# First adj tile loaded on its own ahead of the upper x tiles in a two-layer hypergraph kernel

**Profiler page.** One profiled execution on the slowest core, in us unless ns is written; L12 is line 12 of the kernel. 1 busy time (PEld: TensorE's weight loads), 2 busy tenths in 40 slices (PEclk: granted clock), 3 DMA queues, 4 the chain that ended last, 5 costly groups with the idle time before them and its releaser, 6 DMA issues.

```text
span 622.8 us, 12309 instructions
## 1 busy us (share of the span) xinstructions
PE 615.0 (99%) x4818; PEld 464.7 (75%) x4818; DVE 516.0 (83%) x1141; ACT 360.8 (58%) x752; POOL 125.4 (20%) x144
## 2 busy tenths in 40 slices
PE   8999999999999999999999999999999999999897
PEld 4657587788577876688676886868858688577786
DVE  6799879878998899889898879998898989758532
ACT  4556663783468656585565844778446783436420
POOL 0105439320131303112050120504004030000000
PEclk9999999999999999999999999999999999999999
DMA  8971890199111970129600595108920183001801
GB/s 340 311 220 35 170 336 37 35 170 338 68 35 43 240 328 2 35 73 254 284 18 18 96 284 230 35 0 192 329 89 36 35 188 51 1 1 29 175 1 68
DMA packets 113450, 81.41 MB, mean 131 GB/s; under 512 B 102129, under 2 KB 102769, under 8 KB 108401
## 3 DMA queue, kind: packets, MB, share of 16 engines
q1 hardware_dynamic: 113392, 80.64, 46.5%
HBM read 47.07 MB, written 8.39 MB: 89 GB/s over the span
## 4 chain that ended last, share of the span: by engine, by line
PE 96%; DMA 2%; DVE 1%; SPq 0%; issue 0%; ACT 0%
PE acc L766 18%; PE acc L731 16%; PE acc L688 13%; PE acc L712 13%; PE acc L646 12%; PE acc L615 8%; PE acc L617 8%; PE acc L598 2%; PE acc L748 2%; PE acc L635 2%; DMA adj_in<-adj 1%; PE acc L552 1%; PE acc L554 1%; DMA z<-z_split_ring 1%; PE acc L577 0%; PE acc L563 0%
## 5 line engine op out<-in xcount | busy, mean ns | idle before, releaser
L766 PE MATMUL acc<-edge_means,incidence_t 128*128 128x256 f16 x1024 | 113.1, 273 | 0.0
L766 PEld LDWEIGHTS acc<-edge_means,incidence_t 128*128 128x128 fp8e4 x1024 | 100.2, 98 | 13.1
L731 PE MATMUL acc<-xw_split,incidence 128*128 128x256 f16 x896 | 99.0, 273 | 0.0
L615 PE MATMUL acc<-h_split,incidence 128*128 128x257 f16 x448 | 98.6, 273 | 0.0
L617 PE MATMUL acc<-h_split,incidence 128*128 128x256 f16 x448 | 98.6, 273 | 0.0
L731 PEld LDWEIGHTS acc<-xw_split,incidence 128*128 128x128 fp8e4 x896 | 87.6, 98 | 11.6 <-DVE xw_split L1365 0.2
L803 ACT ACTIVATE edge_means<-acc,edge_inverse 128x256 f16<-128x256 f32 (+1 forms) x128 | 53.7, 471 | 62.5 <-PE acc L731 32.7
L712 PE MATMUL acc<-w_split,z 128*128 128x256 f16 x768 | 85.4, 273 | 1.8 <-DMA z<-z_split_ring 1.8
L688 PE MATMUL acc<-w_split,pt_split 128*128 128x512 f16 x384 | 84.2, 379 | 0.0
L712 PEld LDWEIGHTS acc<-w_split,z 128*128 128x128 f16 x768 | 75.0, 98 | 11.1 <-issue 2.1
L481 POOL TENSOR_TENSOR x_in<-x_in,h_ring 128x256 f32<-128x256 f32 x48 | 46.1, 985 | 155.5 <-ACT h_ring L822 155.5
(11 more groups left out here) (126 smaller groups left out, 832.8 us busy)
## 6 DMA issues: line engine op xcount, KB each, us to landing
adj_in<-adj SPq DMA_DIRECT2D x32, 1024.0 KB, 9.7
out<-residual SPq DMA_DIRECT2D x32, 256.0 KB, 2.6
x_in<-x SPq DMA_DIRECT2D x7, 1024.0 KB, 5.6
edge_weights<-adj SPq DMA_DIRECT2D x7, 512.0 KB, 3.7
x_in<-x SPq DMA_DIRECT2D x2, 512.0 KB, 4.6
z<-w1t SPq DMA_DIRECT2D x1, 512.0 KB, 12.7
xw_split<-w2t SPq DMA_DIRECT2D x1, 512.0 KB, 13.6
incidence_t<-incidence SPq DMA_TRANSPOSE x32, 3.5
```

The source lines that it names most:

```text
L615: nc.tensor.matmul(acc[:, 0:ONE + 1], edges(b, ct, et), h0[:, ct, 0:ONE + 1], start=(ct == 0), stop=False)
L731: last = nc.tensor.matmul(acc[:, 0:DOUT], edges(b, ct, et), xw[:, ct, part, :], start=(ct == 0 and part == HI), stop=(ct == T - 1 and part ...
L766: last = nc.tensor.matmul(acc[:, 0:DOUT], nodes(b, ct, et), edge[:, et, part, :], start=(et == 0 and part == HI), stop=(et == T - 1 and pa ...
```

**Timings so far.**

| what | value |
|---|---|
| time, median of 3 runs | 625.28 us (625.06 to 625.3) |
| profiled execution, its own time | 624.59 us |
| its span | 622.8 us |
| TensorE (PE) busy | 615.0 us, 99% of the span |
| VectorE (DVE) busy | 516.0 us, 83% |
| ScalarE (ACT) busy | 360.8 us, 58% |
| granted TensorE clock, mean | 0.999 of full speed |
| the two x halves, issue and time to landing | 0.72 + 4.0 us, 1.18 + 5.2 us |
| first quarter of adj, issue and time to landing | 1.65 + 7.3 us |

**Task.**

```python
# x: [8, 1024, 256] f32, adj: [8, 1024, 1024] f32, W1: [512, 256], W2: [256, 512]
def conv(x, adj, W, b):
    H = (adj != 0).astype(x.dtype)                 # incidence: nodes x edges
    w = adj.reshape(N, -1)[:, :C]                  # first row of adj
    Dn = inv(einsum('nce,ne->nc', H, w))
    Be = inv(H.sum(axis=1))
    m = Be[:, :, None] * einsum('nce,nch->neh', H, x @ W.T)
    return Dn[:, :, None] * einsum('nce,neh->nch', H, m) + b

h = maximum(layernorm(x), 0)
g = layer_norm(relu(conv(h, adj, W1, b1)), gamma, beta)
out = x + conv(g, adj, W2, b2) + h
```

**Change tried.** The first adj tile gets a load and a semaphore of its own, issued between the two x halves; the second tile is a load of its own behind the upper x half; the other three quarters stay as they are, and there is one load more in all. On VectorE, the inverse root of the lower x tiles comes right behind their variance, then incidence tile 0, then the statistic of x tile 4, then the low half of the first h0 tile; the statistics of tiles 5, 6 and 7 follow. The last group of filler matmuls has two instead of three.

```diff
-    BUSY = (8, 6, 5, 4, 3)
+    BUSY = (8, 6, 5, 4, 2)
...
+        adj_first = sem("adj_first")
...
             sp.dma_start(x_in[:, 0, 0:T // 2, :], x_rows[:, 0:T // 2, :]).then_inc(x_first, 16)
+            sp.dma_start(adj_in[:, 0:1, :], rows(adj, b0)[:, 0:1, :]).then_inc(adj_first, 16)
             sp.dma_start(x_in[:, 0, T // 2:T, :], x_rows[:, T // 2:T, :]).then_inc(x_loaded, 16)
-            for q in range(QUARTERS):
+            sp.dma_start(adj_in[:, 1:2, :], rows(adj, b0)[:, 1:2, :]).then_inc(adj_loaded[0], 16)
+            for q in range(1, QUARTERS):
                 load_adj(b0, q)
...
-                dve.wait_ge(adj_loaded[ct // QT], b.count(16, 16))
+                if isinstance(b.loop, int) and b.offset == 0 and ct == 0:
+                    dve.wait_ge(adj_first, 16)
+                else:
+                    dve.wait_ge(adj_loaded[ct // QT], b.count(16, 16))
...
             variance(x_ln, x_mv, x_stat, x_half, b0, X_STEPS, lower)
+            inverse_root(x_ln, x_mv, x_half, b0, X_STEPS, 1.0, lower)
+            incidence_tile(b0, 0)
             dve.wait_ge(x_loaded, 16)
             x_stat_tile(4)
-            inverse_root(x_ln, x_mv, x_half, b0, X_STEPS, 1.0, lower)
+            first_lo(0, first_hi, first_h0)
             x_stat_tile(5)
-            incidence_tile(b0, 0)
-            first_lo(0, first_hi, first_h0)
             x_stat_tile(6)
             x_stat_tile(7)
             incidence_tile(b0, 1)
```

**Forecast.** TensorE was taken to bound the kernel, busy 615.0 of 622.8 us. A start 0.5 us earlier, less a new wait of 0.25, left 0.25: 625.28 - 0.25 = 625.0 us, range 624.4 to 625.6.

**After the run.** About level: a run takes 0.20% more time than it did.

The changed kernel takes 625.47 us (median of 14 runs, 624.07 to 626.31) where the kernel before, timed beside it, takes 624.39 us (14 runs, 623.07 to 625.3). The ratio is 1.0020, 95% interval 1.0012 to 1.0028: slower by 1.25 us by this ratio (the two medians lie 1.08 apart), where 0.25 us faster was forecast. The earlier median of the kernel before, 625.28, came from three runs that all lie at the upper end of the 14.

The account below looks back on a forecast made before the run.

Parts of the forecast that it names:

- TensorE starts near 9.7, 0.5 us earlier: Opening, stage A of batch 0: incidence tile 0 no longer waits for adj, so TensorE starts near 9.7 instead of 10.19.
- The new wait at tile 1: Stage A, batch 0: tile 1 wanted at 11.45, TensorE goes on near 11.7; a wait of 0.25 us, leaving 0.25 gained.
- ahead, enough for tile 2: Stage A, batch 0, after tile 1: VectorE runs only 0.07 us ahead, enough for tile 2 at 13.46.
- Even 0.25 may vanish: Stage B also waits for transposed incidence, whose trigger hardly moves, so the remaining 0.25 us gain may be lost.
- The clock: Start of stage A: one filler fewer drops TensorE from 2.4 to 1.2 GHz, giving 628.5 us; given little weight.

**Why the prediction was wrong.**

It forecast 0.25 us less and 91% for a change within 0.2%; measured are 1.25 us more, 0.20%. The main cause is the one load more in the queue ahead of the small loads of gamma and beta, not TensorE's start, which did not move (10.19 in both). With that load alone, VectorE's order and the fillers as before, the median was already 0.72 us above the kernel before, of 1.08 with the whole change. In the two profiles of the kernels before and after, the next batch's stage A starts 1.41 us later, in two parts.

- In stage C, 0.58 us: the load makes GpSimd's first all-reduce of the weights 3.7 us late (25.31 to 29.03). That puts VectorE 1.8 us behind, and GpSimd's next tensor operation, late too, falls on two of VectorE's incidence tiles and lengthens them by 0.62. The split of the stage B result between the halves of stage C then comes too late for TensorE, at 48.26 where TensorE could have gone on at 47.75: stage C to the next stage A takes 10.94 us instead of 10.36. As an estimate from these rows, either delay of VectorE alone would have caused no wait.
- Ahead of it, 0.82 us by the start of the degree matmuls, which wait for the transposes of the incidence. With VectorE's order and the fillers alone 0.66 us were lost there, with the quarter merely split nothing (33.24 against 33.23).

With gamma and beta moved ahead of the last adj quarter, and nothing else of the change undone, the all-reduce came at 22.23, the 10.36 were back, and the next batch's stage A started at 52.46 instead of 53.51. With only the first adj quarter split in two loads, the all-reduce was late (28.29) and stage C lost 0.72 us. So the part in stage C comes from the late all-reduce. The other 0.47 us that came back lie ahead of the degree matmuls, and what gave them is not shown.

Point by point:

- **"TensorE starts near 9.7, 0.5 us earlier": failed at its first term.** The prediction gave the adj tile second place in the queue and left the arrival of the lower x half at 4.78. It was used at 5.29 in the changed kernel, at 5.42 in a second profile of it and at 5.25 with gamma and beta early, the three profiles with adj second in the queue; in the five with the upper x half second it was 4.71 to 4.78. Here the transfer in first place paid for what stood in second. From there the order of the steps was as forecast, each about 0.5 later: tile 0 of the incidence right behind the inverse root, one statistic, ScalarE's high half, the low half at 9.62 instead of 9.1, TensorE at 10.19. The adj tile did not need second place either: with the quarter merely split in two loads behind the upper x half, stage A started at 9.65.
- **The new wait at tile 1: right, and smaller.** A gap of 0.25 was forecast because three statistics stand ahead of the second incidence tile; tile 1's matmuls started at 12.11, 0.17 later than without a gap.
- **VectorE "ahead, enough for tile 2": wrong.** The second adj quarter came so late that VectorE waited 0.32 us for it at 12.77, and TensorE started tile 2 at 14.21, 0.35 later than without a gap. The two gaps, 0.17 and 0.35, are the 0.52 us by which stage B was late (25.11 instead of 24.59).
- **"Even 0.25 may vanish" at the transposed incidence: right, and it bounded any gain.** In seven of eight profiles the degree matmuls started 2.08 to 2.11 us after the transposes were off SyncE's queue (in the eighth, 2.20, where TensorE was still busy). Before the change TensorE was busy until just then; a lead could only turn into a wait. With the split alone stage B started 0.45 us early and the degree matmuls at 33.24, as before (33.23). In the changed kernel the second incidence tile, which triggers the transposes, was 0.33 later, the first pair took 8.66 us instead of 8.05, and the degree matmuls started at 34.05. The trigger alone does not set the end of that pair: it started anywhere from 10.79 to 12.14 in the eight profiles and ended within 19.37 to 20.31, each time about 0.2 us before the last of the opening's loads landed (about 19.6 before, 20.5 in the changed kernel, by issue plus time to landing). That the transposes finish only with the loads ahead of them fits all eight, but no run tested it.
- **The step that was missing: what else stands in the queue.** The prediction followed x and adj, put the cost of one load more at nothing without a reason, and did not follow the small loads behind. gamma landed 1.33 us later and GpSimd's copies took 2.40 us instead of 1.71. Then GpSimd stood idle, with VectorE's maximum ready at least 1.25 us before the all-reduce in every profile, for 8.4 to 8.6 us in the changed kernel and its repeat and 8.6 with the split alone, 5.7 to 6.7 in the five others. The Trainium skill, on the page GPSIMD Engine Reference, section Instruction dispatch, says that the first call to a freshly loaded kernel pays an instruction load of approximately 6 us with no visible profile instruction. The idle time in these traces has that look, and the five shorter ones (5.68 to 6.69) are near it; the long ones are beyond it. In the three long cases the copies ended after SyncE had begun to issue the next batch's x and adj loads (20.64 against 20.36 in the changed kernel, 19.67 against 19.56 with the split alone), in the short ones before. That an instruction load waits behind those transfers fits all eight profiles, but was not tested by itself.
- **The clock: no part in it.** With one filler fewer the granted clock stayed at 2.4 GHz (1.00 of full speed from 8 to 14 us, mean 0.999, in both profiles), and the idle gap ahead of stage A shrank from 0.68 to 0.39 us.
- **The range, 624.4 to 625.6, stood around a base of three runs.** That 625.47 lies inside it is luck: the base was 0.89 us above the median of 14 runs (624.39), and the same range around that median would have ended at 624.7. The kernel before has since run from 622.85 to 627.14. Part of the spread stands near the end of the span, where TensorE waits once for transposed z: 1.81 us in the profile before, 1.40 in the one after, 0.96 to 1.4 in the others.

What stays open: the medians of the kernels with the late all-reduce lie 0.72 to 1.22 us above the kernel before, those of the others 0.34 to 0.66, and the intervals of single kernels overlap. The kernel before with nothing but gamma and beta moved had its next stage A where it was (52.15) and still a median 0.43 higher, so differences of this size in time say little by themselves. The split into parts rests on the traces, one profile for each kernel and two for the changed one.

**What to carry to other kernels.**

Before you put a load ahead in a queue, list everything behind it down to the smallest transfer, and follow who waits for each: a 2 KB load can feed an engine whose late result surfaces 30 us later, and the engine's own next work moves with it, perhaps onto another engine's. Look also for the next fixed point behind the stage that you speed up; if a transpose chain ends just when TensorE needs it, a lead there is worth nothing until the chain is shorter. A base for a forecast of a few tenths of a microsecond needs more than three runs.

**What the runs showed of the hardware.**

- A load of 512 KB was ready 0.5 us later when the load behind it was an adj tile (5.25 to 5.42) than when it was the other x half (4.71 to 4.78).
- GpSimd stood idle for 5.7 to 8.6 us between a copy and its first all-reduce, and for 6.9 to 10.1 us again between the second all-reduce and the tensor operation behind it (eight profiles).
- VectorE's rows were longer while GpSimd's tensor operation ran. Two incidence tiles took 1.91 us instead of 1.29 with it running from 40.53 to 41.79, 1.96 with only the first adj quarter split, and a low half 1.76 instead of 0.68 in a second profile of the changed kernel. In those three profiles the longer row (by 0.62, 0.67 and 1.08 us) is what brings the wait into stage C: an estimate that takes it off the end of the split and leaves the rest leaves stage C a loss of about 0.1 us or less. In the five others the operation ran earlier, between 36.7 and 38.8, and stage C had no wait. The Trainium skill, GPSIMD Engine Reference, section Key points, says that GpSimd shares its SBUF interfaces with VectorE and names contention with VectorE instructions in a 2-port mode or with two SBUF inputs; the low half has two inputs (one the other half's output), the incidence tile has one tensor input, so for it only the first case of that sentence could apply. The longer rows agree with it, but no run here moved GpSimd's operation by itself.
